# A decoder layer on eight cores: residual sum in the experts' PSUM bank, v laid out by lag pairs, fewer count sums

**Trace summary.** The page is one execution under the profiler, slowest core; times in us unless marked ns, Lnnn a source line. Parts: engine busy times, 40 slices in busy tenths (PEclk is TensorE's granted clock), DMA queues, the critical chain, the costliest instruction groups (busy, mean ns, idle before and its releaser), DMA issues.

```text
span 83.4 us, 1467 instructions; the slowest of 8 cores (82.9 to 83.4 us)
## 1 busy us (share of the span) xinstructions
PE 75.3 (90%) x530; PEld 55.4 (66%) x530; DVE 57.9 (69%) x161; ACT 34.6 (42%) x80; POOL 39.3 (47%) x63
## 2 busy tenths in 40 slices
PE   3989968999998999999999999986999969989970
PEld 3979835297463566675764447875998959976830
DVE  1196689579999989999989767056263545977530
ACT  6002536388577898755274404300110014372520
POOL 2033172198989849999999972220000020500300
PEclk9999999999999999999999999999999999999999
DMA  0979999999960000000000000000000000000001
GB/s 5 277 155 258 309 302 330 283 370 336 329 247 28 8 0 0 4 0 0 0 4 0 0 0 0 8 0 0 0 0 0 0 0 8 0 0 0 0 0 63
DMA packets 3319, 6.93 MB, mean 83 GB/s; under 512 B 496, under 2 KB 1520, under 8 KB 3184
## 3 DMA queue, kind: packets, MB, share of 16 engines
q1 hardware_dynamic: 3312, 6.84, 26.6%
HBM read 6.71 MB, written 0.13 MB: 82 GB/s over the span
## 4 chain that ended last, share of the span: by engine, by line
PE 50%; POOL 13%; DVE 11%; DMA 10%; SPq 7%; issue 4%; ACT 0%; DVEq 0%; ACTq 0%; POOLq 0%
DMA rows<-in_packed 10%; PE PS L365 9%; SPq L257 7%; PE PS L448 7%; PE PS L464 5%; POOL v_half L785 5%; PE PS L534 5%; PE PS L341 4%; PE PS L540 4%; PE PS L518 2%; PE PS L473 2%; PE PS L419 2%; PE PS L432 2%; POOL v_part L774 2%; POOL w_v L799 1%
## 5 line engine op out<-in xcount | busy, mean ns | idle before, releaser
L931 DVE SCALAR_TENSOR_TENSOR xc<-PS,small,xc 128x446 f32<-128x446 f32 (+2 forms) x30 | 19.1, 672 | 1.7 <-ACT xc L595 1.4
L341 PE MATMUL PS<-before_own 128*128 128x128 f32 x122 | 17.9, 299 | 1.7 <-DVE before_own L878 1.3
L341 PEld LDWEIGHTS PS<-before_own 128*128 128x128 f32 x122 | 16.8, 213 | 2.3 <-DVE before_own L878 1.3
L365 PE MATMUL PS<-hT,w_x 128*128 128x448 f32 x36 | 15.3, 547 | 0.0
L365 PEld LDWEIGHTS PS<-hT,w_x 128*128 128x128 f32 x36 | 6.3, 190 | 4.5 <-issue 4.0
L633 ACT ACTIVATE xc<-xc 128x448 f32<-128x448 f32 x10 | 5.6, 584 | 6.0 <-DVE xc L931 6.0
L595 ACT ACTIVATE xc<-PS,small 128x448 f32<-128x448 f32 x10 | 6.3, 630 | 2.8 <-PE PS L365 1.6
L762 POOL TENSOR_TENSOR rs<-ve,mhalf 128x2 f32<-128x2 f32 x4 | 3.0, 742 | 8.1 <-DVE ve L889 8.1
L838 POOL TENSOR_TENSOR src<-xsd,ex_slot 128x512 f32<-128x512 f32 x6 | 6.3, 1081 | 0.0
L884 DVE BATCH_NORM_STATS2 st<-x_all 128x6 f32<-128x256 f32 x8 | 3.0, 418 | 4.0 <-DMA x_all<-in_packed 3.8
L983 DVE TENSOR_TENSOR past_src<-PS,w_past 128x512 f32<-128x512 f32 x8 | 5.4, 681 | 0.3 <-PE PS L464 0.3
(11 more groups left out here) (167 smaller groups left out, 137.6 us busy)
## 6 DMA issues: line engine op xcount, KB each, us to landing
x_all<-in_packed SPq DMA_DIRECT2D x4, 256.0 KB, 4.9
experts_w<-in_packed SPq DMA_DIRECT2D x1, 1024.0 KB, 12.6
w_x<-in_packed SPq DMA_DIRECT2D x1, 640.0 KB, 8.5
w_z<-in_packed SPq DMA_DIRECT2D x1, 512.0 KB, 8.3
w_out_sb<-in_packed SPq DMA_DIRECT2D x1, 512.0 KB, 9.2
w_qk<-in_packed SPq DMA_DIRECT2D x1, 512.0 KB, 11.7
cb_m<-in_packed SPq DMA_DIRECT2D x1, 448.0 KB, 9.3
rows<-in_packed SPq DMA_DIRECT2D x1, 288.0 KB, 8.6
```

Source lines behind the costliest of these rows:

```text
L341: pe.matmul(PS[:, WARM_BANK, 0:P], before_own[:, :], before_own[:, :], start=True, stop=True)
L365: mm = pe.matmul(unit_psum(n), w_x[:, M_AT[m], kd, :], hT[:, kd, 2 * pair:2 * pair + 2, 0:PAST], start=(kd == 0), stop=(kd == KD - 1))
L931: dve.scalar_tensor_tensor(mine[:, :, tap:], unit_psum(n)[:, :, 0:PAST - tap], conv_w[:, m, HALO - tap:TAPS - tap], mine[:, :, tap:], ALU. ...
```

**Old kernel.**

- median of 3 runs: 85.86 us (85.85 to 86.0)
- the profiled execution: 85.26 us, its span 83.4 us on the slowest core (82.9 to 83.4)
- granted TensorE clock, by core: 0.995 to 1.0
- VectorE, one operation over 128 partitions: 32 columns 0.18 us, 96 columns 0.25 us, 128 columns 0.29 us, 256 columns 0.42 us
- ScalarE, one operation: 128 columns 0.28 us, 256 columns 0.38 us

**Computes.**

```python
x = x + ssm(layernorm(x))                        # stage 1
x = x + experts(layernorm(x), ids, ctx)          # stage 2: 4 experts, one per token
x = x + ffn(layernorm(x))                        # stage 3

# ffn, along an axis of length 4 (b), per position and head:
x = silu(x_prev * conv_w[:, 0] + x * conv_w[:, 1])
q, k, v, g = silu(x @ Wq), x @ Wk, x @ Wv, x @ Wg          # q and k then turned
onehot = one_hot(argmax(softmax(v . router_w)))            # one of 2 routes
norm = 1 / cumsum(onehot)                                  # counts of the same route so far
qk = tril((q * score * norm) @ (k * onehot).T) * HDK ** -0.5
o = qk @ v
out = (silu(g) * (o - mean(o)) / sqrt(var(o) + EPS)) @ Wout
```

**Modification.**

- Before the experts' products an identity matmul writes x1 into their bank (it stands where two `keep_warm` matmuls were), the products accumulate onto it, and the normalisation reads the bank itself. ScalarE copies the sum to SBUF as x2, behind q's activation, for the last sum.
- The counts of equal routes are formed by one addition of lags 1 and 2 and the constant 1, one for the second block, and one for lag 3, instead of three additions in a row.
- ScalarE copies v four times, once for each lag (256, 192, 128 and 64 columns for both halves together), instead of once. VectorE then multiplies all 320 columns of a half at once, and adds each lag for both halves at once; both halves are announced by the same signal.
- Fewer `keep_warm` matmuls around the retention; some PSUM banks are assigned otherwise.

```diff
-WARM_START, WARM_GATE, WARM_NORM, WARM_MASK, WARM_ROUTE, WARM_VALUES, WARM_HEADS = (10, 6, 2, 2), (2, 1), 8, 2, 6, 4, (3, 3)
+WARM_START, WARM_GATE, WARM_NORM, WARM_MASK, WARM_ROUTE, WARM_VALUES, WARM_HEADS = (10, 6, 2, 2), (2, 1), 8, 2, 6, (2, 4), (1, 2)
...
-        v, g, pv, o_sq, dev, inv_dev = sb("v", KD, P), sb("g", KD, P), sb("pv", KD, NPAIR * OWN), sb("o_sq", KD, P), \
+        v, g, pv, o_sq, dev, inv_dev = sb("v", KD, NPAIR * OWN), sb("g", KD, P), sb("pv", KD, NPAIR * OWN), sb("o_sq", KD, P), \
...
-        VAR_BANKS = (4, 6)
+        X2_BANK, K_BANK, O3_BANK = 3, 2, 7
+        WEIGHT_BANKS, VAR_BANKS = (2, 1), (4, 0)
...
-            keep_warm(WARM_MASK)
+            pe.matmul(PS[:, X2_BANK, 0:D], ident[:, :], x1[:, :], start=True, stop=False)
...
-                    mm = pe.matmul(PS[:, 3, 0:D], pm[:, e, m, :], experts_w[:, e, m, :],
-                                   start=(m == 0 and e == 0), stop=(m == KD - 1 and e == E - 1))
+                    mm = pe.matmul(PS[:, X2_BANK, 0:D], pm[:, e, m, :], experts_w[:, e, m, :],
+                                   start=False, stop=(m == KD - 1 and e == E - 1))
...
-            project3(PS[:, 3, 0:2 * DK], lambda kd, n: w_qk[:, kd, (2 + n) * P:(3 + n) * P], 2)
+            project3(PS[:, K_BANK, 0:2 * DK], lambda kd, n: w_qk[:, kd, (2 + n) * P:(3 + n) * P], 2)
             project3(PS[:, 7, 0:DV], lambda kd, n: w_v[:, kd, n * P:(n + 1) * P], KD)
             project3(PS[:, 0, 0:DV], lambda kd, n: w_g[:, kd, n * P:(n + 1) * P], KD)
-            pe.wait_ge(v_sb, 1)
-            keep_warm(WARM_VALUES)
+            pe.wait_ge(v_sb, B)
+            keep_warm(WARM_VALUES[0])
...
-                pe.matmul(PS[:, 2 + vd, 0:NPAIR * OWN], heads_m[:, vd, :], prod[:, :, :].rearrange("p n t -> p (n t)"),
+                pe.matmul(PS[:, WEIGHT_BANKS[vd], 0:NPAIR * OWN], heads_m[:, vd, :], prod[:, :, :].rearrange("p n t -> p (n t)"),
                           start=True, stop=True).then_inc(weights_ps, 1)
-            keep_warm(WARM_VALUES)
+            keep_warm(WARM_VALUES[1])
...
-                mm = pe.matmul(PS[:, 5, 0:D], og[:, kd, :], w_out3[:, kd, :], start=(kd == 0), stop=(kd == KD - 1))
+                mm = pe.matmul(PS[:, O3_BANK, 0:D], og[:, kd, :], w_out3[:, kd, :], start=(kd == 0), stop=(kd == KD - 1))
...
+            act.wait_ge(h3_ready, 1)
+            act.activation(x2[:, :], PS[:, X2_BANK, 0:D], ACT.Copy).then_inc(x2_ready, 1)
             act.wait_ge(pr_ps, 4)
-            act.activation(v[:, :, :], PS[:, 7, 0:DV].rearrange("p (k t) -> p k t", k=KD), ACT.Copy).then_inc(v_sb, 1)
+            for lag in range(B):
+                at, n = PAIR_AT[lag] * OWN, (B - lag) * OWN
+                act.activation(v[:, :, at:at + n], PS[:, 7, 0:DV].rearrange("p (k t) -> p k t", k=KD)[:, :, 0:n], ACT.Copy)\
+                   .then_inc(v_sb, 1)
...
-                act.wait_ge(o_ready, kd + 1)
+                act.wait_ge(o_ready, 1)
...
-                pool.wait_ge(o_ready, kd + 1)
+                pool.wait_ge(o_ready, 1)
...
-                dve.bn_stats(stat[:, :], x[:, :]).then_inc(ln, 1)
+                dve.bn_stats(stat[:, :], x).then_inc(ln, 1)
...
-                dve.tensor_scalar(h[:, :], x[:, :], mean_var[:, 0:1], rstd[:, :], ALU.subtract, ALU.mult)\
+                dve.tensor_scalar(h[:, :], x, mean_var[:, 0:1], rstd[:, :], ALU.subtract, ALU.mult)\
                    .then_inc(done, 1)
-            normalise(x1, x1_ready, st2, mv2, ve2, ln2, rs2, rs2_ready, h2, h2_ready)
+            normalise(x1[:, :], x1_ready, st2, mv2, ve2, ln2, rs2, rs2_ready, h2, h2_ready)
...
-            dve.wait_ge(y2_ps, 1)
-            dve.tensor_tensor(x2[:, :], PS[:, 3, 0:D], x1[:, :], ALU.add).then_inc(x2_ready, 1)
-            normalise(x2, x2_ready, st3, mv3, ve3, ln3, rs3, rs3_ready, h3, h3_ready)
+            normalise(PS[:, X2_BANK, 0:D], y2_ps, st3, mv3, ve3, ln3, rs3, rs3_ready, h3, h3_ready)
...
-            for lag in range(1, B):
-                dve.wait_ge(route, 2 + lag)
-                dve.tensor_tensor(by_batch(cnt[:, :])[:, lag:, :], by_batch(cnt[:, :])[:, lag:, :], pairs(eq, lag), ALU.add)\
-                   .then_inc(route, 1)
+            dve.wait_ge(route, 3)
+            lag1, lag2, lag3 = (pairs(eq, lag) for lag in range(1, B))
+            count = by_batch(cnt[:, :])
+            dve.scalar_tensor_tensor(count[:, 2:, :], lag1[:, 1:, :], 1.0, lag2, ALU.add, ALU.add).then_inc(route, 1)
+            dve.tensor_scalar(count[:, 1:2, :], lag1[:, 0:1, :], 1.0, None, ALU.add).then_inc(route, 1)
+            dve.wait_ge(route, 4)
+            dve.tensor_tensor(count[:, 3:, :], count[:, 3:, :], lag3, ALU.add).then_inc(route, 1)
...
-            dve.tensor_tensor(k_parts[:, :, :, :], PS[:, 3, 0:2 * DK].rearrange("p (s b t) -> p s b t", s=2, b=B),
+            dve.tensor_tensor(k_parts[:, :, :, :], PS[:, K_BANK, 0:2 * DK].rearrange("p (s b t) -> p s b t", s=2, b=B),
...
-            dve.wait_ge(v_sb, 1)
+            dve.wait_ge(v_sb, B)
             for kd in range(KD):
                 dve.wait_ge(weights_ps, kd + 1)
-                done = kd * 2 * (B - 1)
-                def weighed(lag):
-                    at, n = PAIR_AT[lag] * OWN, (B - lag) * OWN
-                    dve.tensor_tensor(pv[:, kd, at:at + n], PS[:, 2 + kd, at:at + n], v[:, kd, 0:n], ALU.mult)\
-                       .then_inc(summed, 1)
-                def added(lag, after):
-                    at, n = PAIR_AT[lag] * OWN, (B - lag) * OWN
-                    dve.wait_ge(summed, done + after)
-                    dve.tensor_tensor(pv[:, kd, lag * OWN:P], pv[:, kd, lag * OWN:P], pv[:, kd, at:at + n], ALU.add)\
-                       .then_inc(summed if lag < B - 1 else o_ready, 1)
-                weighed(0)
-                weighed(1)
-                weighed(2)
-                added(1, 2)
-                weighed(3)
-                added(2, 4)
-                added(3, 6)
+                dve.tensor_tensor(pv[:, kd, :], PS[:, WEIGHT_BANKS[kd], 0:NPAIR * OWN], v[:, kd, :], ALU.mult)\
+                   .then_inc(summed, 1)
+            for lag in range(1, B):
+                at, n = PAIR_AT[lag] * OWN, (B - lag) * OWN
+                dve.wait_ge(summed, lag + 1)
+                dve.tensor_tensor(pv[:, :, lag * OWN:P], pv[:, :, lag * OWN:P], pv[:, :, at:at + n], ALU.add)\
+                   .then_inc(summed if lag < B - 1 else o_ready, 1)
...
-            dve.tensor_tensor(x2[:, :], PS[:, 5, 0:D], x2[:, :], ALU.add).then_inc(out_ready, 1)
+            dve.wait_ge(x2_ready, 1)
+            dve.tensor_tensor(x2[:, :], PS[:, O3_BANK, 0:D], x2[:, :], ALU.add).then_inc(out_ready, 1)
```

**Outcome.** New time over old: 0.9961, so close to no change.

The changed kernel takes 85.60 us in the median of 20 runs (85.03 to 85.99), the kernel before 85.88 us in 20 runs beside it. The ratio is 0.9961 with a 95% interval of 0.9943 to 0.998: 0.3 us faster, and clear of the measurement's noise by a little.

What follows compares the result with a forecast made beforehand. The kernel was taken as one engine-to-engine chain, where only awaited operations count. Terms: -0.45 + 0.05 - 0.25 + 0.2 = -0.45 us; with a little lost at the weights' tight start, 85.45 us, range 85.15 to 85.8 us.

Steps and rivals of the forecast that it cites:

- The experts' sum: Between experts' products and normalisation: VectorE's sum and the step behind it leave the chain, 0.45 us less, identity matmul fitting in.
- The normalisation from PSUM: Normalisation behind the experts' products: reading the PSUM bank was allowed 0.05 us more.
- The counts: Counts of equal routes: two dependent sums of about 0.5 us replace three of 0.75 us, 0.25 us less.
- all passed on to the products: Behind the counts: the whole 0.25 us gained there was to reach the products q*k.
- The copies of v: ScalarE before the retention: four copies take 1.0 to 1.2 us, not 0.38, ending 0.5 us before products q*k are ready.
- nothing to spare: TensorE before the weights: two warming matmuls fill the 0.5 us gap, so the weights' matmuls start just on time.
- the tight start: Start of the weights' matmuls: a little time lost there was included in the forecast of 85.45 us.
- The retention: First multiplication to second Ln: half 1 about 0.45 us earlier, half 0 0.7 us later, both Ln later; 0.2 us lost.
- the way to slower: TensorE before the squares' matmuls: 1 us idle halves the granted clock, time near 86.6 us; slower had chance 0.08.

**Why the prediction was right, and which of its terms missed.**

**Main cause.** The kernel went from 85.88 to 85.60 us because VectorE's sum of x1 and the experts' output left the chain: the statistics behind it start 0.46 us earlier. The stretch from x1's sum, with which stage 1 ends, to the kernel's last sum took 26.47 us before; with this part of the change alone it took 26.15 us, and with the whole change 26.16 us. The new counts bring another 0.15 us net, and the retention with both halves' additions joined takes 0.15 us away.

**The experts' sum: right.** The forecast was 0.45 us less, with the identity matmul hidden where two warming matmuls had been. The traces show 0.46 us. The identity matmul was hidden: the experts' last products start 7.26 us from x1's sum in both kernels.

**The normalisation from PSUM: mis-sized.** The prediction allowed 0.05 us for "the normalisation now reads PSUM". It was 0.14 us on the chain: the statistics take 0.43 us from either source, but the operation that subtracts the mean and scales, 256 columns wide, takes 0.54 instead of 0.41 us. With this operation reading a copy in SBUF it took 0.41 us again, and the stretch fell by 0.12 us to 26.04 us. The Trainium skill, "VectorE: DVE Perf Modes", sections "The perf-mode tier table (the rule you actually need)" and "Why PSUM operands drop a tier", states that a float32 operation with one tensor and scalars gives two results a cycle from SBUF, and one when it reads PSUM; an estimate from that page's 0.96 GHz for 256 columns is 0.13 us more. The traces agree.

**The counts: right in size, wrong in "all passed on to the products".** The forecast was 0.25 us less; the counts' reciprocal starts 0.30 us earlier by them. Half of it was lost two operations later, at the score (VectorE's product of the route's probability and the inverse counts, which scales q): it came so early that it ran beside GpSimd's addition for q and took 0.43 instead of 0.28 us. With GpSimd's addition left out the score took 0.28 us and the stretch 26.01 us. This is a step that the prediction did not have. The trace of before held it: GpSimd's addition ended at 72.73 us, 0.04 us after the score's start at 72.69 us, so anything that moved the score more than GpSimd's addition had to meet it. From x1's sum the score moved by 0.61 us and GpSimd's addition by 0.37 us. The Trainium skill, "SBUF — State Buffer", section "SBUF: two separate sides", says that a VectorE operation with two SBUF inputs and a GpSimd operation that reads SBUF use one shared pair of ports, which one of them holds for its whole instruction while the other waits. The trace agrees in kind: the operation that forms k's parts, with one input in PSUM, took 0.36 us beside the same addition (72.80 us to 73.16 us, GpSimd from 72.90 us), and also 0.36 us with that addition left out. It does not agree in full size: the score ended 0.16 us behind GpSimd's recorded end, and needs 0.28 us alone. The measurement decides, with 0.15 us; the recorded end of a GpSimd operation is rough. That this port, and nothing else of the two operations' overlap, is the reason is not shown by a run.

**The copies of v: right in that they cost nothing, wrong in "nothing to spare".** The forecast was 1.0 to 1.2 us for the four; they took 0.89 us together. They ended 0.8 us before the products q*k were ready, and TensorE still waited 0.20 us for those behind its warming matmuls. The small loss that was added for the tight start did not come: the weights' matmuls start 19.94 us from x1's sum with four copies and with one.

**The retention: right in its mechanism, 0.05 us too large.** The forecast was that half 1 would be ready earlier and half 0 later, so that ScalarE's first Ln, no longer prepared by an early half 0, would start later, a loss of 0.2 us. From the first multiplication, the first square was forecast 2.00 us and the first Ln 2.88 us later; measured were 2.03 and 2.92 us. From the first Ln to the second it took 0.61 us instead of the 0.67 us that were carried over from before. Those 0.67 us had been set by the late second square: the second Ln stood 0.88 us behind it, as far as the first Ln now stands behind its square (0.89 us), while now only the first Ln and Exp stand before the second Ln. The loss was 0.18 us at the second Ln and 0.15 us at the last sum. With the old retention in the changed kernel the stretch was 26.00 us; with only the additions taken back to one half after the other it was 26.03 us. So it is the joint additions that cost, and at most 0.03 us is left for the layout of v, the wide multiplications and the fewer warming matmuls.

**The clock: the way to slower did not come.** The prediction feared that TensorE, idle for about 1 us with fewer warming matmuls, would be granted half the clock. It was idle for 1.07 us before the matmuls of the squares, but the first of those took 0.49 us as before and the last products 1.30 us against 1.32 us. The granted clock was 1.00, the upper of its two levels, from 54.3 to 82.0 us; only behind the last matmul, in the stretch from 82.0 to 84.1 us, was it 0.85.

**The sum.** Forecast: -0.45 + 0.05 - 0.25 + 0.2 = -0.45 us, and 85.45 us with 0.04 us more for the tight start. Measured in the traces: -0.46 + 0.14 - 0.30 + 0.16 + 0.15 = -0.31 us, and 85.60 us. The forecast gain was too large by 0.09 us for PSUM and 0.16 us for the collision, and too small by 0.05 us each for the counts and for the retention. The measured time lies in the range of 85.15 to 85.8 us, but this range reached about as far to either side as the whole gain, and the misses partly offset each other; a time inside it does not speak for each term.

**What to carry to other kernels.**

On a serial chain a sum that a PSUM accumulation can take in is worth its whole length, if the matmul that brings it in is hidden, as here. But what then reads the bank with one tensor operand may be slower than from SBUF: if an idle engine can make the copy in time, let the statistics read the bank and the scaling read the copy. When a chain of two-input VectorE operations moves earlier, look at what GpSimd does at the new time, as well as at the old. Before two halves are merged into fewer, wider operations, ask which later engine used the early half: here ScalarE's Ln needed half 0 early more than it needed half 1 0.45 us sooner. A kernel with both mends, the copy for the scaling and the additions half by half, was not run; by the two stretches of 26.04 and 26.03 us it should have one of about 25.9 us, which is an estimate.

**What the runs showed of the hardware.**

- The same VectorE operation on 128x256 float32 (subtract a mean, multiply by a scale) took 0.41 us from SBUF and 0.54 us from PSUM, while the batch statistics of the same data took 0.43 us from either.
- A VectorE operation with two SBUF operands of 128 columns took 0.43 us instead of 0.28 us when it ran for 0.27 us beside the recorded span of a GpSimd addition; with 0.03 us of overlap, and with none, it took 0.28 us. One of 256 columns with one operand in PSUM took 0.36 us with and without that addition beside it.
- Four ScalarE copies from PSUM of 256, 192, 128 and 64 columns, with no wait between them, took 0.89 us together, where one of 256 columns took 0.38 us.
- The stretch of 26 us from the sum of x1 to the last sum was the same within 0.03 us on all eight cores of each trace, whereas the part ahead of it, where the loads are, varied by up to 1.5 us from core to core in the kernel after.
